# All first-FFN passes of the late chunks moved ahead of channel mix, and every engine's order rewritten

### Which function is being tuned?

```python
def ffn(x):                          # gate, up: 688 x 256, down: 256 x 688, each entry lut[index], 16 entries
    return (silu(x @ gate.T) * (x @ up.T)) @ down.T

x = x + 0.5 * ffn(layernorm(x))
y = layernorm(x)                     # input of the RWKV block
xn = layer_norm(y, ln1_w, ln1_b)
xx = time_shift(xn)                  # the row of the step before
k, v, r = [(xn * m + xx * (1 - m)) @ W.T for m, W in ((tmk, Wk), (tmv, Wv), (tmr, Wr))]
att = wkv(time_decay, time_first, k, v)   # a running maximum and two decayed sums along time
y = y + (sigmoid(r) * att) @ Wo.T
xn2 = layer_norm(y, ln2_w, ln2_b)
xx2 = time_shift(xn2)
ck, cr = [xn2 * m + xx2 * (1 - m) for m in (cmk, cmr)]
y = y + sigmoid(cr @ Wcr.T) * (square(relu(ck @ Wck.T)) @ Wcv.T)   # 1024 hidden units
x = x + y
x = x + 0.5 * ffn(layernorm(x))
```

### Which lines change?

`AHEAD` becomes 3. In the prologue all four late first FFNs (`("A", p)`) stand ahead of the first channel mix (`ck(0, 0, 1)`), the time mix of chunk 0 moves up between pieces of the FFN of late chunk 1, and the lists of all engines are written in new orders, in the start, the pattern and the ending as well. The pieces themselves are the same; the wait counts that depend on their order follow. The diff below is cut to `AHEAD`, the lists of TensorE behind the early part, and ScalarE's start; the lists of VectorE and GpSimd are reordered to match. In the ending, `cv(7, ...)` and `transposes(3, 7)` now stand ahead of `down(1, 6, 9)`, and `cv(7, ...)` ahead of `gate_up(("C", p), 6, 8)`.

```diff
@@ -31,7 +31,7 @@
 NQ = EARLY * CT // QT
 LATE = NC - EARLY
 
-AHEAD = 2
+AHEAD = 3
 
 
 UPROW = 64
@@ -566,18 +566,18 @@
                 a, b, c, f, d = it + AHEAD, it, it - 1, it - 2, it - 3
                 time_mix(b, 0)
                 transposes(2, c, z12_tok, (a_xn2, c + 1))
+                down(1, d, it)
                 time_mix(b, 1)
-                down(1, d, it)
+                ck(c, 0, it)
                 time_mix(b, 2)
-                ck(c, 0, it)
                 ck(c, 1, it)
+                transposes(3, f, z03_tok, (v_zl[3], f + 1))
                 ck(c, 2, it)
+                ck(c, 3, it)
                 cr(c)
-                transposes(3, f, z03_tok, (v_zl[3], f + 1))
-                ck(c, 3, it)
+                gate_up(("C", 0), f, it)
                 cv(c, 0)
                 cv(c, 1)
...
@@ -624,64 +624,64 @@
             early_down(4, 3)
             early_down(5, 3)
             transposes(0, 0, z03_tok, (v_zl[0], 1))
-            gate_up(("A", 0), 0, -2)
...
-            gate_up(("A", 0), 0, -2)
-            gate_up(("A", 1), 0, -2)
-            gate_up(("A", 2), 0, -2)
+            gate_up(("A", 0), 0, -3)
+            gate_up(("A", 1), 0, -3)
+            gate_up(("A", 2), 0, -3)
             transposes(0, 1, z03_tok, (v_zl[0], 2))
-            down(0, 0, -1)
+            down(0, 0, -2)
             transposes(1, 0, z12_tok, (a_xn1, 1))
-            gate_up(("A", 0), 1, -1)
-            gate_up(("A", 1), 1, -1)
-            gate_up(("A", 2), 1, -1)
+            gate_up(("A", 0), 1, -2)
             time_mix(0, 0)
+            gate_up(("A", 1), 1, -2)
+            gate_up(("A", 2), 1, -2)
             transposes(0, 2, z03_tok, (v_zl[0], 3))
-            down(0, 1, 0)
             time_mix(0, 1)
+            time_mix(0, 2)
+            down(0, 1, -1)
+            gate_up(("A", 0), 2, -1)
+            gate_up(("A", 1), 2, -1)
             transposes(1, 1, z12_tok, (a_xn1, 2))
-            gate_up(("A", 0), 2, 0)
-            gate_up(("A", 1), 2, 0)
-            time_mix(0, 2)
-            gate_up(("A", 2), 2, 0)
+            gate_up(("A", 2), 2, -1)
             att_out(0)
+            transposes(0, 3, z03_tok, (v_zl[0], 4))
             time_mix(1, 0)
+            down(0, 2, 0)
+            transposes(2, 0, z12_tok, (a_xn2, 1))
             time_mix(1, 1)
-            transposes(2, 0, z12_tok, (a_xn2, 1))
             time_mix(1, 2)
-            down(0, 2, 1)
+            transposes(1, 2, z12_tok, (a_xn1, 3))
+            gate_up(("A", 0), 3, 0)
+            gate_up(("A", 1), 3, 0)
+            gate_up(("A", 2), 3, 0)
+            cr(0)
+            down(0, 3, 1)
+            att_out(1)
             ck(0, 0, 1)
+            time_mix(2, 0)
             ck(0, 1, 1)
-            transposes(1, 2, z12_tok, (a_xn1, 3))
+            transposes(2, 1, z12_tok, (a_xn2, 2))
             ck(0, 2, 1)
-            cr(0)
+            time_mix(2, 1)
             ck(0, 3, 1)
             cv(0, 0)
-            transposes(0, 3, z03_tok, (v_zl[0], 4))
             cv(0, 1)
             cv(0, 2)
+            ck(1, 0, 2)
             cv(0, 3)
-            att_out(1)
-            gate_up(("A", 0), 3, 1)
-            gate_up(("A", 1), 3, 1)
-            transposes(2, 1, z12_tok, (a_xn2, 2))
-            gate_up(("A", 2), 3, 1)
-            time_mix(2, 0)
-            time_mix(2, 1)
-            down(0, 3, 2)
-            transposes(3, 0, z03_tok, (v_zl[3], 1))
+            ck(1, 1, 2)
             time_mix(2, 2)
-            ck(1, 0, 2)
-            ck(1, 1, 2)
...
@@ -689,40 +689,40 @@
             steady(6)
             time_mix(7, 0)
             transposes(2, 6, z12_tok, (a_xn2, 7))
+            down(1, 4, 7)
+            transposes(3, 5, z03_tok, (v_zl[3], 6))
             time_mix(7, 1)
-            down(1, 4, 7)
+            ck(6, 0, 7)
             time_mix(7, 2)
-            transposes(3, 5, z03_tok, (v_zl[3], 6))
-            ck(6, 0, 7)
             ck(6, 1, 7)
             ck(6, 2, 7)
             cr(6)
             ck(6, 3, 7)
+            cv(6, 0)
             gate_up(("C", 0), 5, 7)
-            cv(6, 0)
-            cv(6, 1)
             att_out(7)
             gate_up(("C", 1), 5, 7)
             gate_up(("C", 2), 5, 7)
+            transposes(2, 7, z12_tok, (a_xn2, 8))
+            cv(6, 1)
             cv(6, 2)
-            transposes(2, 7, z12_tok, (a_xn2, 8))
+            cv(6, 3)
             down(1, 5, 8)
-            cv(6, 3)
             ck(7, 0, 8)
+            ck(7, 1, 8)
             cr(7)
-            ck(7, 1, 8)
+            ck(7, 2, 8)
+            ck(7, 3, 8)
             cv(7, 0)
-            ck(7, 2, 8)
+            cv(7, 1)
             transposes(3, 6, z03_tok, (v_zl[3], 7))
-            ck(7, 3, 8)
+            cv(7, 2)
+            cv(7, 3)
             gate_up(("C", 0), 6, 8)
             gate_up(("C", 1), 6, 8)
             gate_up(("C", 2), 6, 8)
-            cv(7, 1)
-            cv(7, 2)
-            cv(7, 3)
+            transposes(3, 7, z03_tok, (v_zl[3], 8))
             down(1, 6, 9)
-            transposes(3, 7, z03_tok, (v_zl[3], 8))
             gate_up(("C", 0), 7, 9)
@@ -904,189 +904,189 @@
...
             leaves_of(0, (7, 6))
             leaves_of(0, (5, 4))
             leaves_of(0, (0,))
+            decay()
             leaves_of(1, (7, 6))
+            early_normalise(0)
             leaves_of(1, (5, 4))
             leaves_of(1, (3, 2))
-            early_normalise(0)
+            early_z_hi(0)
+            early_z_hi(1)
             leaves_of(1, (1, 0))
+            early_normalise(1)
+            leaves_of(2, (7, 6))
             weight_hi(0)
-            early_z_hi(0)
-            leaves_of(2, (7, 6))
-            early_z_hi(1)
             leaves_of(2, (5, 4))
+            early_z_hi(2)
             leaves_of(2, (3, 2))
-            early_normalise(1)
             leaves_of(2, (1, 0))
+            early_z_hi(3)
             weight_hi(1)
...
```

More of the change, by code:

```diff
@@ L674, in _ @@
-            transposes(1, 3, z12_tok, (a_xn1, 4))
             ck(1, 2, 2)
             cr(1)
+            transposes(3, 0, z03_tok, (v_zl[3], 1))
             ck(1, 3, 2)
             gate_up(("C", 0), 0, 2)
+            gate_up(("C", 1), 0, 2)
+            transposes(1, 3, z12_tok, (a_xn1, 4))
+            gate_up(("C", 2), 0, 2)
             cv(1, 0)
+            att_out(2)
             cv(1, 1)
-            gate_up(("C", 1), 0, 2)
-            att_out(2)
             cv(1, 2)
-            gate_up(("C", 2), 0, 2)
@@ L998, in _ @@
-            weight_hi(8)
+            early_silu(5, 1)
+            split_late_raws(1, 2)
             down_hi(2)
-            split_late_raws(0, 1)
-            early_silu(5, 1)
+            normalise(0, 0, z03_tok, xs[:, EARLY + 0], [(p_t[0], 0)])
             z_hi(0, 0, 0)
-            act.activation(warm[:], mhalf[:, 0:TT], ACT.Exp)
-            silu(("A", 0), 0, -2)
+            split_late_raws(2, 3)
+            tail_lo()
+            silu(("A", 0), 0, -3)
             normalise(0, 1, z03_tok, xs[:, EARLY + 1], [(p_t[0], 1)])
-            split_late_raws(1, 2)
@@ L1021, in _ @@
-            silu(("A", 1), 1, -1)
+            silu(("A", 1), 1, -2)
             hidden_hi(("A", 1), 1, [(p1_dn, EARLY * KI), (p_dn[0], 1)])
-            silu(("A", 2), 1, -1)
-            split_late_raws(4, 5)
+            silu(("A", 2), 1, -2)
+            wkv_exps(0, 0)
+            z_hi(0, 2, 0)
             hidden_hi(("A", 2), 1, [(p1_dn, EARLY * KI), (p_dn[0], 1)])
-            z_hi(0, 2, 0)
+            wkv_exps(0, 1)
+            sigmoid_exp(0)
             normalise(1, 1, z12_tok, xs[:, 1], [(p_t[2], 0)])
-            wkv_exps(0, 0)
@@ L1037, in _ @@
+            carry_state(1)
             hidden_hi(("A", 1), 2, [(p1_dn, EARLY * KI), (p_dn[0], 2)])
-            carry_state(1)
+            silu(("A", 2), 2, -1)
+            z_hi(0, 3, 0)
             act.activation(warm[:], mhalf[:, 0:TT], ACT.Exp)
@@ L1041, in _ @@
             normalise(2, 0, z12_tok, x2, [(p_t[1], min(2, NC))])
+            wkv_exps(1, 0)
             affine(2, 0, xn2, v_cy2, a_cy2, a_xn2, "ln2_w", "ln2_b", [(v_cm, 0)])
-            wkv_exps(1, 0)
+            normalise(1, 2, z12_tok, xs[:, 2], [(p_t[2], 1)])
+            wkv_exps(1, 1)
+            affine(1, 2, xn1, v_cy1, a_cy1, a_xn1, "ln1_w", "ln1_b", [(v_xm, 6)])
+            sigmoid_exp(1)
+            silu(("A", 0), 3, 0)
+            hidden_hi(("A", 0), 3, [(p1_dn, EARLY * KI), (p_dn[0], 3)])
@@ L1044, in _ @@
+            silu(("A", 1), 3, 0)
+            silu(("A", 2), 3, 0)
+            hidden_hi(("A", 1), 3, [(p1_dn, EARLY * KI), (p_dn[0], 3)])
+            carry_state(2)
+            hidden_hi(("A", 2), 3, [(p1_dn, EARLY * KI), (p_dn[0], 3)])
+            tanh(0)
+            act.activation(warm[:], mhalf[:, 0:TT], ACT.Exp)
             cmk_hi(0)
-            wkv_exps(1, 1)
             relu(0, 0, 1)
-            normalise(1, 2, z12_tok, xs[:, 2], [(p_t[2], 1)])
+            hidden_hi(("M", 0), 0, [(p_dn[0], 4), (p_cv, 0)])
@@ L1066, in _ @@
```

(246 more changed lines are left out.)

208 lines of the change are left out of this document (86 added, 122 removed).

### What does the profiler show before the change?

The page is one execution under the profiler, slowest core; times in us unless marked ns, Lnnn a source line. Parts: engine busy times, 40 slices in busy tenths (PEclk is TensorE's granted clock), DMA queues, the critical chain, the costliest instruction groups (busy, mean ns, idle before and its releaser), DMA issues. The chain is left out here.

```text
span 418.9 us, 7554 instructions
## 1 busy us (share of the span) xinstructions
PE 379.0 (90%) x2644; PEld 352.8 (84%) x2644; DVE 326.6 (78%) x586; ACT 290.7 (69%) x518; POOL 198.8 (47%) x284
## 2 busy tenths in 40 slices
PE   0158999998994999999999999999999999999986
PEld 0146888688993999999999999999999999999975
DVE  3899999557589799797897897898798889573312
ACT  5999998666795683984677686686586686636222
POOL 5300002458823645753637539439438465645413
PEclk9998999999998999999999999999999999999989
DMA  7900001220000000000000000000000000000000
GB/s 205 308 17 2 2 0 47 81 76 2 2 0 0 2 1 2 2 2 0 2 25 2 2 25 2 2 0 27 0 2 27 0 2 28 0 27 2 0 27 25
DMA packets 10245, 10.21 MB, mean 24 GB/s; under 512 B 1456, under 2 KB 8800, under 8 KB 10208
## 3 DMA queue, kind: packets, MB, share of 16 engines
q1 hardware_dynamic: 10208, 9.74, 7.5%
HBM read 7.64 MB, written 2.10 MB: 23 GB/s over the span
## 5 line engine op out<-in xcount | busy, mean ns | idle before, releaser
L1768 POOL TENSOR_TENSOR hid_lo<-hval,hid_hi 128x512 fp32r<-128x512 f32 x56 | 72.9, 1311 | 56.0 <-ACT hid_hi L734 55.9
L397 PE MATMUL gu<-z_hi,w_gu_hi 128*128 128x256 f32 (+1 forms) x264 | 68.0, 289 | 1.6 <-ACT z_hi L734 1.4
L397 PE MATMUL gu<-z_hi,w_gu_lo 128*128 128x256 f32 (+1 forms) x264 | 65.7, 281 | 0.0
L734 ACT CAST hid_hi<-hval 128x512 fp32r<-128x512 f32 x68 | 41.8, 617 | 29.4 <-DVE hval L1260 14.3
L397 PEld LDWEIGHTS gu<-z_hi,w_gu_hi 128*128 128x128 f32 (+1 forms) x264 | 50.2, 190 | 2.4 <-issue 1.4
L744 ACT ACTIVATE leaf<-bits,lutb,lutd 128x512 f32<-128x512 int32 (+1 forms) x69 | 48.5, 779 | 3.9 <-DVE bits L1161 3.9
L397 PEld LDWEIGHTS gu<-z_hi,w_gu_lo 128*128 128x128 f32 (+1 forms) x264 | 50.1, 190 | 0.2
L397 PE MATMUL gu<-z_lo,w_gu_hi 128*128 128x256 f32 (+1 forms) x264 | 44.4, 279 | 0.0
L397 PEld LDWEIGHTS gu<-z_lo,w_gu_hi 128*128 128x128 f32 (+1 forms) x264 | 36.6, 189 | 0.0
L1731 POOL TENSOR_TENSOR veps<-mv,eps 128x2 f32<-128x2 f32 x20 | 3.9, 193 | 65.7 <-DVE mv L1236 65.4
L397 PE MATMUL gu<-cmk_hi,w_ck_hi 128*128 128x256 f32 x128 | 34.3, 301 | 0.0
(11 more groups left out here) (200 smaller groups left out, 1138.3 us busy)
## 6 DMA issues: line engine op xcount, KB each, us to landing
out<-xs SPq DMA_DIRECT2D x8, 256.0 KB, 2.1
w_sq<-in_square SPq DMA_DIRECT2D x5, 256.0 KB, 3.5
xs<-in_x SPq DMA_DIRECT2D x2, 512.0 KB, 4.8
xs<-in_x SPq DMA_DIRECT2D x4, 256.0 KB, 5.5
raw_ck<-in_wck SPq DMA_DIRECT2D x2, 512.0 KB, 4.3
raw_cv<-in_wcv SPq DMA_DIRECT2D x4, 256.0 KB, 3.6
idx_gu<-in_gate SPq DMA_DIRECT2D x5, 128.0 KB, 4.0
idx_gu<-in_up SPq DMA_DIRECT2D x5, 128.0 KB, 4.4
```

The source lines that it names most:

```text
L397: mm = pe.matmul(o, l, m, start=first, stop=last, skip_group_check=True)
L734: return act.copy(dst, src)
L1768: pool.tensor_tensor(hid[1][:, hid_pair(tile)], whole, hid[0][:, hid_pair(tile)].bitcast(F32), ALU.subtract).then_inc(lo_of(stage, p, 1)[0 ...
```

### What were the times without the change?

| quantity | value |
|---|---|
| time, median of 3 runs | 422.35 us (420.61 to 423.3) |
| the profiled execution's own time | 420.65 us |
| span in the profile | 418.9 us |
| TensorE (PE) busy | 379.0 us, 90% |
| VectorE (DVE) busy | 326.6 us, 78% |
| ScalarE (ACT) busy | 290.7 us, 69% |
| GpSimd (POOL) busy | 198.8 us, 47% |
| HBM read and written | 7.64 and 2.10 MB |

### What was predicted before the run?

TensorE was taken to bound the kernel nearly everywhere; 422.35 less 6 us (prologue), 2 (start) and 2 (ending), plus 2 for new waits in the pattern, gave 414.35, about 414 us, with 406 to 422 us eight times in ten.

### Did it help?

The kernel now needs 2.4% less time.

The changed kernel took 412.14 us (median of 4 runs, 411.55 to 412.45) against 422.81 us (420.61 to 423.30) for the kernel before, measured beside it: a ratio of 0.9756, with a 95% interval of 0.9718 to 0.9793. That is 2.4%, or 10.3 us of 422.8, inside the range and near its middle. The profiled execution took 412.37 us, with a span of 410.6 us.

What follows compares the result with a forecast made beforehand.

Steps and rivals of the forecast that it cites:

- TensorE bounds the kernel, and three places lose time: Whole kernel: TensorE bounds it nearly everywhere, its work stays the same, and time is lost in prologue, start and ending.
- time mix of chunk 0 earlier, FFN pieces under its chain, 6 us: Prologue: starting that time mix earlier with late FFN pieces under the chain wins back 6 of 9.4 us.
- 73 missing matmuls: Prologue, 21 us from 126 us: 90 matmuls against 163 at the earlier rate, a shortfall worth 9.4 us.
- That VectorE keeps some of it: Prologue: VectorE is busy for 18.0 of 21 us, so only 6 of the 9.4 us come back.
- The start, predicted at 2 us: Start: normalising the second quarter ahead of five weight leaves cuts TensorE's 7.1 us wait, for a gain of 2 us.
- The ending, predicted at 2 us: Ending: cv(7) ahead of chunk 6's second FFN covers the last layer norm, winning 2 of 3.7 us.
- The term of 2 us lost in the reordered pattern: Steady pattern, already full: its new order adds back 2 us of new small waits.
- The way to a slower kernel: Chunks 1 and 2: late FFN pieces delay channel mix, the hole moves; about 428 us, slower by over 1%: 0.10.

### Why was the prediction right in its sum, and where its terms were off?

The main cause of the 10.3 us is the hole in TensorE's work around `att_out` of chunk 0 (in the profile before, TensorE had nothing in work for 5.4 of the 21 us from 126 to 147 us, and a lower clock behind that), and what cured most of it was the order of pieces, on all engines, up to that `att_out`. Putting the whole prologue back to its old order costs 6.3 us (418.45 against 412.14 us); putting only the part up to that `att_out` back costs 4.65 us (416.79), only the part behind it 2.0 us (414.17). The change named in the title, all late first FFNs ahead of any channel mix, stands in that second part, with other moves: together they are a third of the prologue's gain and a fifth of the whole. What is left, about 3.3 us by the ratio of the kernel with only the prologue put back (0.9921, interval 0.9895 to 0.9947), belongs to start, pattern and ending. The kernels were measured at different times, each beside the kernel before, whose own executions lie up to 3.4 us apart, so 6.3 and 3.3 give the 10.3 only roughly.

- **The step "TensorE bounds the kernel, and three places lose time" was right.** The spans agree: its busy time hardly moved (379.0 to 376.8 us), while the span fell by 8.3 us, in just those places: start 1.4, prologue 3.4, ending 2.9 us, and 0.6 us in the pattern.
- **The step "time mix of chunk 0 earlier, FFN pieces under its chain, 6 us" was right in mechanism.** The chain on VectorE begins at 114.0 instead of 117.6 us and is about as long (13.6 and 13.9 us), and `att_out` starts within 0.1 us of its end in both traces. The wait of 4.5 us ahead of that `att_out` is gone, since FFN pieces now last until then, and the stretch up to it went from 44.6 to 42.0 us. In the changed kernel two multiplications moved back behind one `down` started the chain 5.5 us later and cost 6.5 us (418.64 us), though not as a wait ahead of `att_out`: VectorE did its next piece, which frees a bank, only behind the first scans of the chain, and TensorE waited 3.1 us for that. The prologue's gain came out as 6.3 us by the runs. In the two profiled executions it is only 3.4 us: the kernel before was profiled in one of its quicker executions (420.65 us), with a clock of 0.92 from 126 to 147 us, where the trace with the old prologue put back has 0.76.
- **What it missed is how the 6 us are made up,** so that its 6 fits the 6.3 is in part luck. It took the wait and the slow clock as one count of 73 missing matmuls worth 9.4 us, and a guessed share of that. From the profile before, 5.4 us without work and 0.08 of 21 us of clock make about 7 us, an estimate. The runs part the gain: about 2.6 us is the wait up to `att_out`, about 3 us the half clock behind it (the same new order behind `att_out` took 73.7 us when the clock fell and 70.8 us when it did not), and up to 1.5 us the order behind it (72.2 against 70.8 us, both at full clock, the first from the slowest of five executions). These are differences of traces, so they add to the 6.3 us only roughly.
- **That VectorE keeps some of it, the reason for taking 6 of 9.4 us, stands as an argument.** It was busy for 56.7 of the 64 us from 104 to 168 us in the changed kernel. No run made VectorE lighter, so that it holds the rest was not shown. Nor do the runs separate ScalarE's part: within the chain it loads function tables once in the changed kernel and four times before, though the chain is only 0.4 us shorter.
- **The start, predicted at 2 us, was mis-sized a little, for the reason given.** Its first `gate_up` came 5.0 us earlier (27.1 to 22.2 us), and the first late one only 1.4 us: ScalarE, busy for 21.0 of the 21 us from 20 to 41 us before and after, gives the weights no sooner. The second quarter is now normalised ahead of six leaves, not the five that the prediction counted. The start was not put back alone; its 1.4 us rest on the traces, 86.6 and 87.0 us in the two with the old start and 85.2 to 86.1 in the six with the new one.
- **The ending, predicted at 2 us, gave 2.9 us in the traces, 1.1 us of which its order may have brought.** With the old ending in the changed kernel the ending took 81.0 instead of 79.9 us, and the kernel 413.18 us, an interval that overlaps that of the changed kernel; the new ending itself took 79.9 to 81.1 us in five traces. The remaining 1.8 us are a fall of the clock to 0.72 that the profiled execution of the kernel before had and the old ending in the new kernel, with the same two waits, had not.
- **The term of 2 us lost in the reordered pattern was wrong,** and it is the larger part of the gap between the 8 us forecast and the 10.3 measured. The pattern's four passes took 132.3 us instead of 132.9. Even that gain goes with the prologue: with the old order between `att_out` of chunk 0 and the pattern, the new pattern took 133.0 us.
- **The way to a slower kernel, late FFN pieces that delay channel mix so that the hole moves on, did not come about,** but a nearby one is real: with the time mix of chunk 0 moved up alone in the kernel before, on three engines but not the pieces around it, the kernel took 425.44 us, 0.9% more than before (interval 0.6 to 1.3%). The hole did move, to a transposition that waited 3.0 us for ScalarE, and the wait of 4.6 us ahead of `att_out` stayed.

The Trainium skill bears on this in one place: its page "TensorE: Matmul & The Clock Gate" says, in the section "HAM oscillation — how this bites in real kernels", that a wait of TensorE, there for a DMA, can let the clock fall, so that the work behind it starts slow. The trace agrees, here with a wait for VectorE: the eight matmuls of `att_out` took 3.78 us behind a wait of 4.4 us, and 1.99 us without it.

### What carries over to other kernels?

Where engines run lists in order, count what stands on TensorE between the start of a long chain and its consumer: here a chain of 13.9 us was under-filled by 4.5 us, and starting it earlier, with FFN work that had to be done anyway beneath it, gave the largest part of the gain. Move a chain with all its neighbours on every engine: moved by itself it brought a wait of 3.0 us elsewhere and lost 0.9%. And count a wait of several microseconds on TensorE together with the clock behind it: here the wait cost about 2.6 us and the clock, in the executions in which it fell, about 3 us more.

### What did the runs show of the hardware that was not expected?

The granted clock made the kernel before unsteady and left the changed one steady. In 17 executions of the kernel before, nine took 420.1 to 420.7 us with a mean granted clock of 0.987 to 0.991, and eight took 422.0 to 423.5 us with 0.979 to 0.983; four of the changed kernel took 411.6 to 412.5 us with 0.995 to 1.000. So a small part of the measured gain is a loss which came in some executions only, and the trace of one execution misses it. The same page of the Trainium skill says, in the section "What's actually happening", of the start of a kernel that the number of its slow matmuls changes from run to run of the same kernel. Here the mean clock changes from run to run too, 0.979 to 0.991; in which matmuls the executions without a profile were slow, no run shows.

What TensorE did before the clock fell: behind one wait of 4.4 to 4.6 us ahead of `att_out` it fell to half in all four traces that have that wait. Two executions of one of these kernels (415.42 and 415.72 us, mean clock 0.996, against 419.15 us and 0.986 in the one profiled) suggest that it does not fall, or not for as long, in every execution; no trace shows it. With two multiplications moved back, the waits were 1.2, 0.8, 0.8 and 3.1 us within 13 us, 5.8 us together, and the clock stayed at 1.00 in the profiled execution. The same two waits of 1.0 and 0.8 us in the old ending were followed by a fall in two traces, that of the kernel before (0.72 over 6 us) and that with the time mix of chunk 0 moved up in it (0.74, the line below), and by none with the old ending in the changed kernel. At half clock the same eight matmuls took 3.78 us, at full clock 1.89 to 1.99, the two levels of 1.2 and 2.4 GHz.

```profile
407.00:413.00 6.00, 6.00 (x42) 6.00 (x42) 0.69 (x1) 1.22 (x2) 0.28 (x1) 0.74 0.01 3
```
